# Graph transformer layer: the order of the edge sums in the joint pass, three weight and row loads moved, and a combining stage of three buffers

**Profiler page.** One profiled execution on the slowest core, in us unless ns is written; L12 is line 12 of the kernel. 1 busy time (PEld: TensorE's weight loads), 2 busy tenths in 40 slices (PEclk: granted clock), 3 DMA queues, 4 the chain that ended last, 5 costly groups with the idle time before them and its releaser, 6 DMA issues. The chain is left out here.

```text
span 4041.4 us, 62724 instructions
## 1 busy us (share of the span) xinstructions
PE 3289.0 (81%) x21812; PEld 2617.6 (65%) x21813; DVE 1929.8 (48%) x4387; ACT 1126.5 (28%) x2419; POOL 1504.2 (37%) x1514
## 2 busy tenths in 40 slices
PE   7966888888889879999899956877887888569940
PEld 7964666666666568899799944544554555359940
DVE  4843555555555544444322214444444444543347
ACT  2332333333333333333322212222222221313321
POOL 1334555565566400000000025554555552223346
PEclk9988999999999989999999967888888889569975
DMA  6645776776777465543767747777777774837767
GB/s 195 217 169 191 218 224 213 214 229 211 214 228 219 140 194 137 140 136 114 159 86 86 88 166 234 238 240 227 236 234 237 239 252 132 267 109 242 236 219 258
DMA packets 276407, 786.74 MB, mean 195 GB/s; under 512 B 81806, under 2 KB 94817, under 8 KB 272902
## 3 DMA queue, kind: packets, MB, share of 16 engines
q0 software_dynamic: 97216, 416.71, 33.7%
q1 hardware_dynamic: 178886, 366.15, 31.4%
HBM read 676.48 MB, written 167.42 MB: 209 GB/s over the span
## 5 line engine op out<-in xcount | busy, mean ns | idle before, releaser
L937 POOL DMA_INDIRECT k_rows<-tab,k_pick x576 | 581.7, 1010 | 428.1 <-PE k_num L1392 229.7
L2151 POOL DMA_INDIRECT m_rows<-tab,m_e x500 | 496.3, 993 | 471.1 <-PE m_out L2470 258.6
L1392 PE MATMUL k_num<-k_rows,k_wt 128*32 128x385 f32 (+1 forms) x3200 | 347.8, 499 | 75.7 <-issue 57.6
L1392 PEld LDWEIGHTS k_num<-k_rows,k_wt 128*32 128x32 f32 x3200 | 111.8, 111 | 245.2 <-issue 212.3
L142 PE MATMUL g_prod<-g_w_hi,g_h_h 128*128 128x384 f32 x768 | 257.3, 335 | 4.2 <-DVE g_h_l L1759 4.2
L144 PE MATMUL g_prod<-g_w_hi,g_h_l 128*128 128x384 f32 x768 | 257.3, 335 | 0.0
L143 PE MATMUL g_prod<-g_w_lo,g_h_h 128*128 128x384 f32 x768 | 257.1, 335 | 0.0
L1654 PE MATMUL f_prod<-f_a_h,f_w_hi 128*128 128x512 f32 (+1 forms) x672 | 253.6, 377 | 2.1 <-DVE f_w_lo L1597 2.0
L1656 PE MATMUL f_prod<-f_a_h,f_w_lo 128*128 128x512 f32 (+1 forms) x672 | 246.4, 367 | 0.0
L1655 PE MATMUL f_prod<-f_a_l,f_w_hi 128*128 128x512 f32 (+1 forms) x672 | 246.3, 366 | 0.0
L2450 PE MATMUL m_pj<-m_w,m_at 128*128 128x384 f32 x600 | 220.3, 520 | 21.3 <-DVE m_x L2261 20.4
(11 more groups left out here) (365 smaller groups left out, 7584.0 us busy)
## 6 DMA issues: line engine op xcount, KB each, us to landing
agg<-k_outb SPq DMA_DIRECT2D x100, 384.0 KB
f_a_in<-agg SPq DMA_DIRECT2D x100, 384.0 KB, 7.4
g_h<-h SPq DMA_DIRECT2D x25, 1024.0 KB, 13.3
ys<-e_y SPq DMA_DIRECT2D x56, 384.0 KB
h<-f_e SPq DMA_DIRECT2D x16, 1024.0 KB, 5.1
tab<-q_xn SPq DMA_DIRECT2D x25, 388.5 KB, 6.0
tab<-g_row SPq DMA_DIRECT2D x25, 385.5 KB, 5.0
m_own<-tab SPq DMA_DIRECT2D x25, 385.5 KB, 7.3
```

The lines of the kernel that those rows point to most:

```text
L937: pool.indirect_dma_start(rows[:, place(u, n), :], None, dram["tab1"], at, bounds_check=bound, oob_is_err=False).then_inc(rows_in[i], 16)
L1392: mm = pe.matmul(num[i][o, 0:n], wt[u % 2][:, v, o], rows[:, place(u, 2 * (half + v) + g), a:a + n], start=(v == 0), stop=(v == 1), tile_p ...
L2151: pool.indirect_dma_start(rows[:, place(h, c) + k, :], None, tab, bass.IndirectOffsetOnAxis(ap=e[h % 4][:, 0, k * SLOTS + c:k * SLOTS + c ...
```

**Starting point.**

- time, median of 3 runs: 4044.73 us (4035.63 to 4048.31)
- time of the profiled execution: 4043.03 us
- its span: 4041.4 us
- TensorE matmul busy: 3289.0 us (81%)
- VectorE busy: 1929.8 us (48%)
- ScalarE busy: 1126.5 us (28%)
- GpSimd busy: 1504.2 us (37%)
- mean granted clock of TensorE: 0.893
- HBM read and written: 676.48 MB and 167.42 MB

**Computes.**

```python
def _gat_layer(x, src, dst, W, a_src, a_dst, bias, concat):
    h = (x @ W).reshape(N, H, C)
    al_s = jnp.einsum('nhc,hc->nh', h, a_src)
    al_d = jnp.einsum('nhc,hc->nh', h, a_dst)
    e = jax.nn.leaky_relu(al_s[src] + al_d[dst], NEG_SLOPE)
    m = jax.ops.segment_max(e, dst, num_segments=N)
    ex = jnp.exp(e - m[dst])
    denom = jax.ops.segment_sum(ex, dst, num_segments=N)
    msg = h[src] * (ex / (denom[dst] + 1e-16))[:, :, None]
    out = jax.ops.segment_sum(msg, dst, num_segments=N)
    ...
# linear attention, 12 heads, 256 random features
out = jnp.einsum('bhnm,bhmd,bhn->bhnd', q_prime, context, d_inv)
out = out @ w_proj.T + b_proj
# experts, top 2 of 8
y = jnp.einsum('besh,eho->beso', gelu(x @ W1 + b1), W2) + b2
out = jnp.einsum('beso,bse->bso', y, expert_weights)
out = (out - mu) * rsqrt(var + LN_EPS) * ln_g + ln_b
# the whole
xn = _layernorm(x)
x = x + gnn(xn) + mix(xn)
x = x + ffn(_layernorm(x))
```

**Modification.** In the joint pass, edge sums 2, 3 and 4 of tile t-1 are issued at the ends of steps 0, 1 and 2 instead of 1, 2 and 3; TensorE's turn for the maximum stands behind the first projection of step 4 instead of ahead of it, and VectorE does its sums of tile t-1 ahead of the maximum. In routing, the six loads of the experts' first weights stand behind the loop over tiles instead of in its tiles 8 to 13. In the expert stage the synchronizing engine also loads the first six tiles of rows that the combining stage needs, behind the last six stores. In the combining stage these rows have six buffers instead of four, the sum y three instead of two, and VectorE does the weighted sum of tile t+1 between the scaling and the last addition of tile t.

```diff
--- before.py
+++ after.py
@@ -44,6 +44,7 @@
 EROOM = EP + CAP
 DHID = 192
 HC = DHID // 2
+REST = 6
 ETILES = (2 * N + NEXP * (P - 1)) // P
 CTXW = HEADS * 2 * VW
 MIXW = CTXW + NT * HEADS
@@ -2013,7 +2014,7 @@
     RING = 36
     XR = 4
     HALF = ((0, 384), (384, D + 1 - 384))
-    SUMMED = ((), (2,), (3,), (4,), (), ())
+    SUMMED = ((2,), (3,), (4,), (), (), ())
     tab = dram["tab2"]
     with Pool(nc, "m" if merged else "c") as s:
         pj_h, pj_l = s.sb("pj_h", [P, M], F32R), s.sb("pj_l", [P, M], F32R)
@@ -2377,10 +2378,10 @@
                             residual(t - 1, 0)
                         if merged and t < NT and g == 3:
                             edge_logits(t)
+                        if merged and t >= 1 and g == 4:
+                            sums(t - 1)
                         if merged and t < NT and g == 4:
                             edge_maxima(t)
-                        if merged and t >= 1 and g == 4:
-                            sums(t - 1)
                         if merged and t < NT and g == 5:
                             edge_shift(t)
                     if t >= 1:
@@ -2488,12 +2489,12 @@
                                 heads_out(t, g - 1)
                         if t >= 1 and g in (2, 3):
                             att_turns(t - 1, g - 2)
-                        if merged and t < NT and g == 4:
-                            edge_turn(t)
                         if merged and t < NT and g == 5:
                             edge_spread(t)
                         if t >= 1 and g in (4, 5):
                             project(t - 1, g - 4)
+                        if merged and t < NT and g == 4:
+                            edge_turn(t)
                         if merged and t >= 1:
                             for c in SUMMED[g]:
                                 edge_sums(t - 1, c)
@@ -2579,9 +2580,8 @@
                     sp.dma_start(moe["b1"][:, :], io["eb1"].partition_broadcast(P)).then_inc(c_in, 16)
                     for dst_, src_ in ((ids, "token_ids"), (tri, "below"), (ones, "all_ones"), (folds, "folds")):
                         sp.dma_start(dst_[:, :], io[src_]).then_inc(c_in, 16)
-                if 8 <= t < 8 + KC:
-                    k = t - 8
-                    sp.dma_start(moe["w1"][:, k, :], io["eW1"][k * P:(k + 1) * P, :]).then_inc(w_in, 16)
+            for k in range(KC):
+                sp.dma_start(moe["w1"][:, k, :], io["eW1"][k * P:(k + 1) * P, :]).then_inc(w_in, 16)
             sp.wait_ge(c_in, 16 * CONSTS)
             sp.wait_ge(w_in, 16 * KC)
             for b in range(XR):
@@ -2863,6 +2863,10 @@
                 sp.wait_ge(y_done, j + 1)
                 sp.wait_ge(z_done, j + 1)
                 sp.dma_start(dram["ys"][j * P:(j + 1) * P, :], y[j % YR][:, :]).then_inc(y_out[j % YR], 16)
+                t = j - (ETILES - REST)
+                if t >= 0:
+                    sp.wait_ge(xs_out[t % SR], 16 * (t // SR + 1))
+                    sp.dma_start(moe["rest"][t][:, :], dram["xs"][t * P:(t + 1) * P, :]).then_inc(moe["rest_in"][t], 16)
             for b in range(YR):
                 sp.wait_ge(y_out[b], 16 * ((ETILES - b + YR - 1) // YR))
             for b in range(SR):
@@ -3028,13 +3032,14 @@
 def phase_combine(nc, io, dram, keep, moe, out):
 
     R = 4
+    XR = REST
+    x, x_in = moe["rest"], moe["rest_in"]
     with Pool(nc, "o") as s:
-        x = [s.sb(f"x{b}", [P, D]) for b in range(R)]
         g = [[s.sb(f"g{i}{b}", [P, D]) for b in range(R)] for i in range(2)]
-        y = s.sb2("y", [P, D])
+        y = [s.sb(f"y{b}", [P, D]) for b in range(3)]
         gain = s.sb("gain", [P, D])
         st, mv, vps, rstd = s.sb("st", [P, 2, 6]), s.sb("mv", [P, 2]), s.sb("vps", [P, 1]), s.sb("rstd", [P, 1])
-        c_in, x_in, stored = s.sem("c_in"), [s.sem(f"x_in{b}") for b in range(R)], [s.sem(f"stored{b}") for b in range(R)]
+        c_in, stored = s.sem("c_in"), [s.sem(f"stored{b}") for b in range(XR)]
         g_in = [[s.sem(f"g_in{i}{b}") for b in range(R)] for i in range(2)]
         (gather_go, part_done, y_done, stats_done, stats_seen, mean_done, vps_done, rstd_done, gain_done, sum_done) = (
             s.sem(n) for n in ("gather_go", "part_done", "y_done", "stats_done", "stats_seen", "mean_done", "vps_done", "rstd_done",
@@ -3044,24 +3049,21 @@
         @blk.sync
         def _(sp):
             def load_x(t):
-                if t >= R:
-                    sp.wait_ge(stored[t % R], 16 * (t // R))
-                sp.dma_start(x[t % R][:, :], dram["xs"][t * P:(t + 1) * P, :]).then_inc(x_in[t % R], 16)
+                sp.wait_ge(stored[t % XR], 16 * (t // XR))
+                sp.dma_start(x[t % XR][:, :], dram["xs"][t * P:(t + 1) * P, :]).then_inc(x_in[t % XR], 16)
 
             def store(t):
                 n = LAST if t == NT - 1 else P
                 sp.wait_ge(sum_done, t + 1)
-                sp.dma_start(out[t * P:t * P + n, :], x[t % R][0:n, :]).then_inc(stored[t % R], 16)
-
-            load_x(0)
+                sp.dma_start(out[t * P:t * P + n, :], x[t % XR][0:n, :]).then_inc(stored[t % XR], 16)
+
             sp.dma_start(gain[:, :], io["ln_g"].partition_broadcast(P)).then_inc(c_in, 16)
-            load_x(1)
             for t in range(NT):
-                if t + 2 < NT:
-                    load_x(t + 2)
+                if t >= 2 and t + XR - 2 < NT:
+                    load_x(t + XR - 2)
                 store(t)
-            for b in range(R):
-                sp.wait_ge(stored[b], 16 * ((NT - b + R - 1) // R))
+            for b in range(XR):
+                sp.wait_ge(stored[b], 16 * ((NT - b + XR - 1) // XR))
 
         @blk.gpsimd
         def _(pool):
@@ -3084,30 +3086,42 @@
         def _(act):
             for t in range(NT):
                 act.wait_ge(g_in[0][t % R], 16 * (t // R + 1))
-                if t >= 2:
-                    act.wait_ge(sum_done, t - 1)
-                act.activation(y[t % 2][:, :], g[0][t % R][:, :], ACT.Copy, scale=moe["gate"][:, 0, t:t + 1]).then_inc(part_done, 1)
+                if t >= 3:
+                    act.wait_ge(sum_done, t - 2)
+                act.activation(y[t % 3][:, :], g[0][t % R][:, :], ACT.Copy, scale=moe["gate"][:, 0, t:t + 1]).then_inc(part_done, 1)
 
         @blk.vector
         def _(dve):
-            for t in range(NT):
-                b = t % 2
+            def both(t):
+                b = t % 3
                 dve.wait_ge(part_done, t + 1)
                 dve.wait_ge(g_in[1][t % R], 16 * (t // R + 1))
+                dve.scalar_tensor_tensor(out=y[b][:, :], in0=g[1][t % R][:, :], scalar=moe["gate"][:, 1, t:t + 1], in1=y[b][:, :],
+                                         op0=ALU.mult, op1=ALU.add).then_inc(y_done, 1)
+
+            def result(t):
+                b = t % 3
+                dve.wait_ge(gain_done, t + 1)
+                dve.wait_ge(rstd_done, t + 1)
+                dve.wait_ge(x_in[t % XR], 16 * (t // XR + 1))
+                dve.scalar_tensor_tensor(out=x[t % XR][:, :], in0=y[b][:, :], scalar=rstd[:, 0:1], in1=x[t % XR][:, :], op0=ALU.mult,
+                                         op1=ALU.add).then_inc(sum_done, 1)
+
+            both(0)
+            for t in range(NT):
+                b = t % 3
+                dve.wait_ge(y_done, t + 1)
+                if t:
+                    dve.wait_ge(gain_done, t)
+                layernorm_stats(dve, y[b], st, mv, stats_done, stats_seen, mean_done, t)
                 if t == 0:
                     dve.wait_ge(c_in, 16)
-                dve.scalar_tensor_tensor(out=y[b][:, :], in0=g[1][t % R][:, :], scalar=moe["gate"][:, 1, t:t + 1], in1=y[b][:, :],
-                                         op0=ALU.mult, op1=ALU.add).then_inc(y_done, 1)
-                dve.wait_ge(y_done, t + 1)
-                layernorm_stats(dve, y[b], st, mv, stats_done, stats_seen, mean_done, t)
                 dve.wait_ge(mean_done, t + 1)
                 dve.scalar_tensor_tensor(out=y[b][:, :], in0=y[b][:, :], scalar=mv[:, 0:1], in1=gain[:, :], op0=ALU.subtract,
                                          op1=ALU.mult).then_inc(gain_done, 1)
-                dve.wait_ge(gain_done, t + 1)
-                dve.wait_ge(rstd_done, t + 1)
-                dve.wait_ge(x_in[t % R], 16 * (t // R + 1))
-                dve.scalar_tensor_tensor(out=x[t % R][:, :], in0=y[b][:, :], scalar=rstd[:, 0:1], in1=x[t % R][:, :], op0=ALU.mult,
-                                         op1=ALU.add).then_inc(sum_done, 1)
+                if t + 1 < NT:
+                    both(t + 1)
+                result(t)
 
 
 def phase_ffn(nc, io, dram, keep, out):
@@ -3119,8 +3133,10 @@
                "gate": s.sb("gate", [P, 2, NT]), "pos": s.sb("pos", [P, 2, NT], I32), "list": s.sb("list", [P, ETILES], I32),
                "up_at": s.sb("up_at", [1, ETILES], I32), "down_at": s.sb("down_at", [1, ETILES], I32)}
         phase_route(nc, io, dram, keep, moe)
-        phase_experts(nc, io, dram, keep, moe)
```

(5 more changed lines are left out.)

**Predicted.** Each stage has another bound: round trips in the joint pass, full DMA engines in routing, VectorE's work and waits in combining. Gains of 48 + 14 + 12 = 74 us from 4044.7 give 3971 us, 8 in 10 between 3925 and 4015.

**Effect.** Slower: a run takes 1.7% more time than it did.

The changed kernel takes 4113.95 us (median of 8 runs, 4101.93 to 4120.64); the kernel before takes 4045.58 us in 8 runs. The ratio is 1.0171, with a 95% interval of 1.0156 to 1.0187: 68 us slower, where 74 us less was forecast. "A turn of the pass" is the work on one tile; "the turns of a step" (m_turn) are TensorE's transposes.

A forecast was written before the change was run, and what follows sets the result against it.

The forecast's parts named there:

- a chain of round trips in which no engine is full: Joint pass: turns bound by round trips between TensorE, ScalarE and VectorE; TensorE shows 243 of 300 us, DMA 0.73.
- the edge sums, issued a step earlier, fill TensorE's wait ahead of its second group of transposes: Joint pass: one group of sums fills the 3.18 us wait for ScalarE's copy; 2 us a turn, 48 us over 24.
- hidden backlog of matmuls: Joint pass: part of TensorE's wait may be backlog of pipelined matmuls, a reason to count 2 of 5.0 us a turn.
- The rival in the prediction: Joint pass: delayed maximum lengthens each turn by 2 us, 4067 us with the later stages' 26 us; slower given 0.04.
- Routing's weights behind the loop: Routing: six weight loads, 4.7 MB, leave the DMA-full loop for the tail, where they cost nothing; 14 us gained.
- Combining, forecast at 12 us: Combining: the next tile's weighted sum fills VectorE's 17.7 us wait for GpSimd's root; 12 us, early loads included.

**Why the prediction was wrong.**

The main cause: the edge sums, issued one step earlier, free ring slots one step earlier, so GpSimd issues 12 gathers in one run where it issued 8; TensorE's completions (the signals for VectorE, ScalarE and GpSimd) come late while that run lasts and the last of them in a batch 2.4 us behind its end, and a turn of the joint pass (the work on one tile) waits for it: 44.3 us instead of 40.1 (medians), 85 us over the pass. With the earlier sums alone undone the kernel took 3991.9 us, with the earlier sums kept and the other move in the pass undone 4088.0 us, beside 3995.9 us for the kernel before. With everything as changed and one more wait of GpSimd, which cuts the run back to 8, it took 3982.2 us beside 4000.2 us.

- That the joint pass is a chain of round trips in which no engine is full held: after the change TensorE is busy 213 of 300 us and the DMA engines 0.67 of them.
- That the edge sums, issued a step earlier, fill TensorE's wait ahead of its second group of transposes, worth 2 us of at most 5 us a turn and 48 us in all, is the step that failed. The wait did shrink, from 3.18 to 1.79 us in the one turn of the pass shown and from 79.6 to 32.2 us over the whole pass, but TensorE's wait for ScalarE's exponentials grew from 1.9 to 145.5 us, and the turn got 4.2 us longer. The step counted TensorE's rows as if their ends were the moments at which others go on. In the trace of before, rows that ended by 3120.6 us released VectorE and ScalarE only at 3126.5 us. Such waits, marked "remote" (the signal came too long after the row's end to be put down to it) or put down to a DMA of another stage, were set aside as hidden backlog of matmuls or not counted; they were the term that decides. The Trainium skill, in "Perfetto Trace Analysis", section "Tensor Engine Instruction (MATMUL, LD_WEIGHTS)", says that a TensorE row's end is computed from the instruction's size and not observed, and that the semaphore update comes behind it. The trace agrees, with an update 11.7 us behind a row's end (3133.63 and 3145.35 us).
- What earlier sums set off was not followed: their signals are also what lets GpSimd gather. The prediction looked at what the sums cost TensorE and not at who waits for them. Even with the run of gathers cut back to 8 the earlier sums don't show the 48 us: that kernel stands at 0.9950 of the kernel before and the one with the sums put back at 0.9989, some 16 us apart, and their joint passes took 956.3 and 952.2 us.
- The rival in the prediction, a maximum's turn that lengthens each turn by 2 us, was not the reason for the slower kernel: without that move the turn was 44.35 us all the same. Where the sums were back in place, a difference of two runs puts its cost at some 15 us in the whole pass, but with the earlier sums the pass was no longer with the move (1051.9 and 1056.2 us, in two kernels whose gathers bring fewer bytes or rows) than without it (1058.9 us). So a cost of the move is not shown.
- Routing's weights behind the loop, forecast at 14 us, came near: from the last edge sum to the first expert product the time fell by 13.0 us, with the six loads of weights (4.7 MB) now behind the loop. In the five other traces with this change it was 169.7 to 175.3 us, beside 182.3 and 182.9 us without it, so 7 to 13 us; it was not undone by itself.
- Combining, forecast at 12 us, came near: 13.5 us, with VectorE's wait for GpSimd's root of the layer norm down from 17.7 to 2.6 us. Which of its parts gave how much was not tried.

What stays open is how the run holds TensorE's signals. With gathers of a third of the bytes a turn stayed at 44.2 us, with gathers of 16 instead of 128 rows at 44.3 us, so neither the traffic nor the number of rows makes the turn long. The Trainium skill, in "Trainium Architecture — The Big Picture", section "What this means for kernel authors", says that the engines' side of SBUF and the DMA side can't contend; the 44.2 us with a third of the bytes agree with that. Not every gather holds signals: later in a turn of the kernel before (3127.43 to 3138.41 us), where VectorE works through the edge weights, GpSimd issues 8 more gathers, some of them 1.9 us apart, and TensorE's signals are at most 1.3 us late. A kernel without gathers in this pass wasn't tried.

**What to carry to other kernels.**

Before work is moved ahead, list all engines that wait for its signal, and ask what each will start sooner: here a producer that came earlier made another engine's run of gathers half as long again, and one wait more on that engine took the kernel from 1.0171 to 0.9950 of the kernel before, by these two ratios some 90 us. Read when a result reaches its reader from the reader's row, not from the end of a matmul's row; where waits of several engines end together long after it, look for what ends just then. A term that is counted from a wait on one engine needs that reading first.

**What the runs showed of the hardware.**

- In one turn of the pass in the changed kernel, TensorE's semaphore updates came up to 11.7 us behind the end of their rows while GpSimd issued indirect gathers 1.25 us apart, and then four within 0.2 us (3145.35, 3145.41, 3145.50 and 3145.55 us for sums, turns, head products and the attention's turns). In the kernel before, 97% of them came within 0.05 us in the expert stage, where gathers are rare, and all in the two dense stages without any (1438 to 2362 us).
- The batch came the later the longer the run: 1.1 us behind the end of runs of 4 and 2.4 us behind runs of 12 in the changed kernel, 1.7 us behind runs of 8 in the kernel before (medians).
- Beside gathers with a third of the bytes or an eighth of the rows they were nearly as late: 11.0 us (3120.66 to 3131.68) and 8.9 us (3114.07 to 3122.95).
- A gather of 16 rows took GpSimd 0.83 us and one of 128 rows 0.95 us, so nearly all of that time goes with the instruction and little with its rows.
